# Unread matmuls on TensorE in the norms, fills and drains of a four-layer cross-attention kernel

### What does this kernel compute?

```python
# L0: self-attention, cross-attention (both with 8-bit fake quantisation, 16 heads), gated FF
x = attn_q(ln(x), ln(x)) + x
x = attn_q(ln(x), ctx) + x
a, g = split(ln(x) @ ff_w1 + ff_b1); x = a * gelu(g) @ ff_w2 + ff_b2 + x
# L1: cross-attention, 8 heads, no output projection
x = x + softmax(q(ln(x)) @ k(ln(ctx)).T / sqrt(16)) @ v(ln(ctx))
# L2: cross-attention, 16 heads, then a SiLU feed-forward
x = x + cross(ln(x), ln(ctx)) @ Wo + bo;  x = x + silu(x @ W1 + b1) @ W2 + b2
# L3: cross-attention, 16 heads, then a final layer norm
x = ln(x + cross(x, ctx) @ Wo + bo) * gamma + beta
```

### What does the change do?

A helper issues bf16 matmuls of 128 rows by 128 columns of weights and 309 moving columns, whose result nothing reads. It is called with 36 of them in every norm but the first (six norms), with 4 in every step before `t = 0` of the five attention pipelines (11 steps in `quant_attention`, 8 in `cross`), and with 4 in each of the steps 58 to 66 of `quant_attention`, after a wait for the bank `P`.

```diff
+def busy_work(nc, T, bank, n):
+    for _ in range(n):
+        nc.tensor.matmul(bank[:, 0:3 * ROWS_T], T['identb'][:, :], T['sel8'][:, :], start=True, stop=True)
...
 # quant_attention, TensorE, step t (T0 = -11)
                     turned_scores(t - 3, 0, sel2, t, s_R2)
+                if t < 0:
+                    busy_work(nc, T, ST[1][:, 1, :], 4)
+                if B - 7 < t < B + 3:
+                    wait_p_free(t)
+                    busy_work(nc, T, P, 4)
                 if (g := x_group(t)) is not None:
...
 # cross, TensorE, step t (T0 = -8)
                                      stop=True).then_inc(*s_y.up())
+                if t < 0:
+                    busy_work(nc, T, ST[1][:, 1, :], 4)
                 if (g := k_group(t)) is not None:
...
-def norm_of(nc, T, name, stats, mean, rstd, scratch, n):
+def norm_of(nc, T, name, stats, mean, rstd, scratch, n, bank=None):
...
+        if bank is None:
+            bank = es.enter_context(nc.psum_tensor(f"{name}_busy", [128, BANK], F32))
+
+        @block.tensor
+        def _(pe):
+            if c:
+                busy_work(nc, T, bank, 36)
...
-        norm_of(nc, T, "ctx_norm", cst[:, :], cme[:, :], crs[:, :], T['scratch'], CT)
+        norm_of(nc, T, "ctx_norm", cst[:, :], cme[:, :], crs[:, :], T['scratch'], CT, PT[7])
```

### Where does the old version spend its time?

One profiled execution on the slowest core, in us unless ns is written; L12 is line 12 of the kernel. 1 busy time (PEld: TensorE's weight loads), 2 busy tenths in 40 slices (PEclk: granted clock), 3 DMA queues, 4 the chain that ended last, 5 costly groups with the idle time before them and its releaser, 6 DMA issues. The chain is left out here.

```text
span 2023.2 us, 76641 instructions
## 1 busy us (share of the span) xinstructions
PE 1811.9 (90%) x30742; PEld 1380.6 (68%) x30742; DVE 1292.8 (64%) x3255; ACT 1209.6 (60%) x2088; POOL 840.9 (42%) x1817
## 2 busy tenths in 40 slices
PE   0899999858999998799899997999999989999990
PEld 0477777645777776466577774888886767888880
DVE  5699999864788885655467774666651004666658
ACT  0488988843778886323267773666664435666650
POOL 1588888624788874311122222222222222222214
PEclk9999999965899996899889996999999997999995
DMA  6000000000000000000000000000000000000002
GB/s 206 10 12 9 9 11 9 6 1 10 10 11 13 11 11 4 0 0 0 1 2 3 3 3 8 11 11 12 12 12 2 0 0 12 11 11 12 12 9 83
DMA packets 81757, 29.02 MB, mean 14 GB/s; under 512 B 64912, under 2 KB 77264, under 8 KB 81296
## 3 DMA queue, kind: packets, MB, share of 16 engines
q1 hardware_dynamic: 79840, 20.60, 4.7%
q10 hardware_dynamic: 1584, 3.71, 0.5%
HBM read 10.42 MB, written 4.19 MB: 7 GB/s over the span
## 5 line engine op out<-in xcount | busy, mean ns | idle before, releaser
L928 POOL TENSOR_TENSOR cross_kbd<-cross_kT,consts 128x308 f32<-128x308 f32 (+1 forms) x192 | 117.7, 615 | 580.4 <-PE cross_T L718 574.1
L713 PE MATMUL cross_T<-cross_qT,cross_kbd 32*103 32x128 f32 (+1 forms) x4096 | 320.4, 284 | 0.3
L706 PE MATMUL cross_S<-cross_kbd,cross_qT 32*128 32x308 f32 (+1 forms) x1536 | 277.8, 438 | 6.3 <-DVE cross_mx L964 4.9
L713 PEld LDWEIGHTS cross_T<-cross_qT,cross_kbd 32*103 32x103 f32 (+1 forms) x4096 | 236.8, 160 | 1.9 <-ACT cross_mT L841 0.8
L986 DVE TENSOR_REDUCE cross_mx<-cross_S 128x8 f32<-128x616 f32 (+1 forms) x192 | 133.0, 693 | 148.2 <-PE cross_S L706 148.2
L706 PEld LDWEIGHTS cross_S<-cross_kbd,cross_qT 32*128 32x128 f32 x1536 | 119.2, 188 | 117.3 <-issue 111.7
L964 DVE TENSOR_REDUCE cross_mx<-cross_S 128x8 f32<-128x616 f32 (+1 forms) x192 | 132.3, 689 | 92.2 <-PE cross_S L706 89.6
L750 PE MATMUL cross_O<-cross_E,cross_vz 103*32 103x128 f32 (+1 forms) x5120 | 183.5, 279 | 2.6 <-DVE cross_o L1000 2.6
L828 ACT ACTIVATE cross_E<-cross_T 103x768 f32<-103x768 f32 (+1 forms) x192 | 141.7, 738 | 59.9 <-PE cross_T L718 57.4
L1124 PE MATMUL L_ff_H<-L_ff_hT,L_ff_w 128*128 128x512 f32 x384 | 173.0, 601 | 0.0
L505 DVE TENSOR_REDUCE self_mx<-self_S 128x8 f32<-128x1024 f32 x128 | 155.7, 1217 | 5.7 <-PE self_S L207 5.0
(11 more groups left out here) (229 smaller groups left out, 4656.4 us busy)
## 6 DMA issues: line engine op xcount, KB each, us to landing
out<-fin_y SPq DMA_DIRECT2D x16, 256.0 KB, 2.3
cross_vz<-cross_vf SPq DMA_DIRECT2D x64, 38.5 KB
self_kbd<-self_kT SPq DMA_DIRECT2D x64, 32.0 KB, 1.8
cross_kbd<-cross_kT SPq DMA_DIRECT2D x64, 19.2 KB, 1.8
mats<-in_mats ACTq DMA_DIRECT2D x1, 1216.0 KB, 8.9
cross_vz<-cross_vf SPq DMA_DIRECT2D x32, 26.0 KB
cross_vz<-cross_vf SPq DMA_DIRECT2D x32, 25.5 KB
L_ff_w<-in_L_ff_w ACTq DMA_DIRECT2D x3, 256.0 KB, 16.2
```

The lines of the kernel that those rows point to most:

```text
L706: last = nc.tensor.matmul(S[:, g, 0:COLS], q_of(b, j), k_of(b, j), start=True, stop=True)
L713: nc.tensor.matmul(ST[u][0:RT, g, t * N:(t + 1) * N], k_of(b, j)[:, c0:c0 + RT], q_of(b, j), start=(t == 0), stop=False, skip_group_check= ...
```

### How fast was the old version?

| what | value |
|---|---|
| median of three runs | 2026.23 us |
| profiled execution | 2025.04 us, span 2023.2 us |
| mean granted TensorE clock | 0.928 |
| TensorE matmul (PE) busy | 1811.9 us, 90% |
| VectorE (DVE) busy | 1292.8 us, 64% |
| ScalarE (ACT) busy | 1209.6 us, 60% |
| GpSimd (POOL) busy | 840.9 us, 42% |

### Faster or slower?

Run time went up by 0.54%.

Over 20 executions of each, the changed kernel takes 2043.11 us (2026.13 to 2046.02) against 2029.40 us (2016.21 to 2037.35) before: the ratio is 1.0054, with a 95% interval of 1.0034 to 1.0075. It is slightly slower. Its profiled execution took 2040.34 us with a span of 2038.5 us, 15.3 us above the span before, although the mean granted clock rose from 0.928 to 0.953. The 20 times of the changed kernel lie in two groups: three at 2026.13 to 2030.40 us with a mean clock of 0.963 to 0.966, and 17 at 2038.89 to 2046.02 us with 0.950 to 0.954. The profiled execution is one of the 17.

A forecast was written before the change was run, and what follows sets the result against it. The prediction took TensorE's matmul rate at half clock to set the end where the change acts. From 2026 us it took 46 us saved and added 25 us paid, giving 2005 us, range 1985 to 2045.

The forecast's parts named there:

- The fills raise the clock: Fills of cross0 to cross3: added matmuls raise the clock, saving 20 and 3 us in cross0, about 4 in each other.
- The norms: Six norms of 2.5 us: 36 added matmuls last 5.4 us, so 2.5 to 3 us more each, about 16 us.
- The price of one added matmul: Wherever added: a bf16 matmul of 309 columns takes an estimated 0.15 us at full and 0.3 us at half clock.
- To hold it in the drains: Drains of cross0 and self0: added matmuls hold the clock, saving about 8 and 3 us, for 2 to 3 us paid.
- The sum: Whole kernel: 46 us saved and 25 us paid turn 2026 us into 2005 us.
- The rival: Fills, norms and drains: added matmuls do not raise the clock, about 2070 us; slower by over 1% had chance 0.18.
- A reading: Half-clock stretches: VectorE, ScalarE and GpSimd idle for a third to a half, so the matmul rate sets the end.

### Why was the prediction wrong?

Predicted were 2005 us (range 1985 to 2045) and a gain; measured are 2043.11 us, 0.5% slower than before (interval 0.3 to 0.8%). The main cause of the outcome is the price of the matmuls in the norms: with those alone taken out the kernel takes 2014.98 us, 28 us less. They use up the gain of the fills (21 to 24 us), and the matmuls in the drains add about 9 us. The step of the prediction that failed furthest is another: that the added matmuls hold the clock in the drains. The drains were to save 11 us for 2 to 3 and cost about 9 instead, 17 us off; the norms were 10 to 12 us off and the fills 4 to 7.

- **The fills raise the clock: right, the size somewhat too large.** The forecast was 35 us saved in the fills against 7 us paid there, 28 net. With only the fills' matmuls the kernel took 2008.00 us, 24 us below the 2031.63 us of the kernel before beside it; by the ratio (0.9897, interval 0.9838 to 0.9955) it is 21 us. In that kernel's trace cross0 came to its 8th result 16.5 us sooner (forecast 19 net), and cross2 and cross3 together gained 5.4 us (forecast 8). In the start of cross0 the changed kernel passed 538 matmuls from 500 to 525 us where it was 382, and the first eight results came 6 us closer together. In cross1 about 4 us were forecast, and little came: norm4 and cross1 took 224.68 us with the fills' matmuls alone and 222.43 us with those of fills and drains, against 223.63 us. In the changed kernel the clock was at 1.00 all through that fill, but TensorE was busy 9.23 of the first 12.5 us only, which suggests that its rate did not set the pace there.
- **The norms: mechanism right, size too small.** The forecast was 2.5 to 3 us more in each of six, 16 us. It costed all 36 matmuls at full clock, 5.4 us. The one norm behind a feed-forward does run at full clock: its 36 take 4.90 us, and its block 5.17 us instead of 2.51. In the other five they run at half clock for some of the time and take 6.40 to 7.69 us; norm5's take 7.69 us, its block 7.95 us. The six groups last 39.7 us in this trace, and each block ends about 0.3 us behind its group, so an estimate from these numbers is 26 us more in all. Taking them out saved 28 us beside the drain's matmuls (25 and 23 us where the slower executions are compared with the slower and the faster with the faster) and 26 us without those. With 8 in each norm they end inside its 2.5 us, and the kernel took 2016.01 us, as without any.
- **The price of one added matmul: right by luck.** The estimate of 0.15 us at full clock took 1.02 us for one float32 matmul of 512 columns and a quarter of its time per column for bf16. But the row counts two (x2), and one by itself, the last of the two, took 0.59 us from start to end:

```profile
989.61 1.02 PE L1124 MATMUL L_ff_H<-L_ff_hT,L_ff_w 128*128 128x512 f32 x2
990.03 0.59 PE L1124 MATMUL L_ff_H<-L_ff_hT,L_ff_w 128*128 128x512 f32 x1
```

  Back to back one follows the other after 0.42 to 0.43 us. The added ones measured 4.90 / 36 = 0.14 us, which per column is about half of that and not a quarter. The two errors nearly cancel.
- **"To hold it in the drains": this step failed.** The forecast was 8 us saved in cross0 and 3 in self0, for 2 to 3 us. In the profile of the changed kernel the clock fell to 1.2 GHz at about 758.8 us, between the last projection (752.25 us) and the first added matmul (762.90 us). From there four a step did not raise it, and each of them cost twice as much (0.28 us against 0.14 at full clock). The last ten results of cross0 took 57.19 us, against 47.09 us at the same half clock without them and 42.85 us before. Keeping only their wait gave 47.64 us, so it was the matmuls. The forecast had put the fall at 775 us "when the last projections are done"; in the kernel before the last ones stand at 756.7 us, and the clock fell 18 us behind them. In self0 the added matmuls did not hold the clock either: it fell at about 410 us in the kernel before (0.93 in the 2.5 us from 407.5, 0.50 in the next) and in the changed one (1.00 and 0.62). Its last ten results took 46.95 to 48.24 us in three traces with added matmuls and 43.94 us in a fourth, against 44.50 to 45.39 us in four traces without.
- **Where they do hold the clock.** In the profiled execution of the kernel without norm matmuls they met a clock still at full and held it, and the same ten results took 41.31 us. Begun five steps earlier they also held it, yet gained nothing over leaving them out (2034.48 against 2034.33 us): from the 1st to the 64th result cross0 took 2.9 us less, and self0 4.5 us more, where the same matmuls were added.
- **The sum.** Forecast: 46 saved, 25 paid. By the runs: 21 to 24 won net by the fills, 26 to 28 paid in the norms, 7 to 9 in the drains. That is 9 to 16 us slower, and the two medians differ by 13.7 us.
- **The rival** named ahead, a clock that the matmuls don't raise, with 2070 us, came true in one place only, the drain of cross0.
- **A reading.** The prediction had VectorE, ScalarE and GpSimd idle for a third to a half where the clock was half. In the windows of the kernel before at half clock (475 to 525 us and 775 to 800 us) they were idle for 38 to 58%, which bears out its point that TensorE set the pace there.

The drain of cross0 also fits the spread between executions. The kernels with the drain's matmuls and none or 8 in the norms share two groups of times, 1999.58 to 2005.65 us (7 of 20, mean clock 0.958 to 0.963) and 2013.60 to 2023.33 us (13 of 20, 0.946 to 0.952). One execution of each group was traced: the faster had the drain of 41.31 us and the slower that of 57.20 us, and self0 was 5.2 us longer in the faster one; the spans differ by 12.0 us. The changed kernel has the same two groups (3 and 17 of 20), and its trace, of the slower one, has 57.19 us; its faster group has no trace, and that its drain was held there is not shown. If so, the step that failed held in 3 of 20 executions. Between these groups lie 8 us or more. With the fills' matmuls but none in the drains there is no gap above 3 us: 2029.82 to 2038.15 us with the norms' matmuls, and 2006.46 to 2008.62 us in four executions without.

Not settled is why the clock in cross0 falls sometimes at the 54th result (five of the traces with the fills' matmuls) and sometimes 12 us later (the kernel before, in its one trace), or is still full when the drain's matmuls begin.

### What carries over to other kernels?

Matmuls that only keep TensorE's clock up are free while they end inside a wait that is there anyway: 8 in a norm of 2.5 us cost nothing, and gained nothing either; 36 cost up to 5.4 us each time. Cost them at 1.2 GHz unless the trace shows the clock up in that place: five of the six groups here met it at half. Put them where long work at half clock follows that TensorE sets the pace of (the fills here: 21 to 24 us won), not where the pipeline is about to end. Look at how many instructions a row of the profile counts before taking a price from it, and read the granted clock at the very instant of the first one before counting on it to hold anything.

### What did the runs show of the hardware?

- TensorE can be busy without a gap and stay at half clock. In cross0 before, TensorE was busy 24.93 of 25 us from 475 us on at 0.50 and 25.00 of the next 25 us at 0.55; in the changed kernel's drain it was busy 10.00 of 10 us at 0.50 twice in a row, with four 128 x 128 bf16 matmuls in every step. The Trainium skill, page "TensorE: Matmul & The Clock Gate", in the section on the HAM clock gate, puts it as "the default state is throttled, and activity releases the throttle". The norms agree with it: the 36 matmuls of norm5 ran from 1237.74 us to 1245.43 us, and the granted clock was 0.50 from 1240.0 to 1242.5 us and 0.81 in the next 2.5 us. The two stretches of 0.50 above do not: there a TensorE that the profile shows as busy kept the half clock for tens of us.
- The same code was seen at either clock: one and the same drain took 57.19 and 57.20 us in two kernels and 41.31 us in a third. In the first two the clock fell 4 to 5 us ahead of the drain's first added matmul, in the third 31 us behind it.
- The clock can fall although the added matmuls go on: in self0 of the changed kernel they run from 376.3 to 415.6 us, and the granted clock was 1.00 from 407.5 to 410.0 us, with TensorE busy 0.81 of the 2.5 us, then 0.62 for 2.5 us and 0.50 behind.
- The price of one added matmul of 309 columns, from the back-to-back groups: 4.90 us / 36 = 0.14 us at full clock and 2.22 us / 8 = 0.28 us at half, the latency of the last one included.
